# Threshold arithmetic moved from ScalarE to GpSimd in a top-p graph attention kernel; two tiles' passes take turns; arms of a branch exchanged

**Profile.** How to read it: one execution, slowest core, us unless ns; L and a number is a source line. 1 busy time by engine, 2 the same in 40 slices (tenths; PEclk the granted TensorE clock), 3 DMA queues, 4 the chain that set the end, 5 groups by cost and what they waited for, 6 DMA issues and landing times.

```text
span 2575.8 us, 44043 instructions
## 1 busy us (share of the span) xinstructions
PE 2045.4 (79%) x15407; PEld 1790.3 (70%) x15407; DVE 2011.0 (78%) x3784; ACT 1853.4 (72%) x2917; POOL 776.0 (30%) x1525
## 2 busy tenths in 40 slices
PE   3659999999998996178877887788488792899998
PEld 1338888878877894067766776677377791888888
DVE  3498888798879831688788878888987734999996
ACT  3578788887888733999988788788488621666665
POOL 0124333353335301333433442543234301111110
PEclk9679999999999997589989899899789895999999
DMA  2102222222222232012333243233233336445451
GB/s 57 41 19 90 90 90 95 92 91 87 93 94 75 93 121 79 2 52 69 65 77 74 75 79 77 73 77 76 38 77 75 95 95 199 173 182 201 174 191 62
DMA packets 73984, 235.88 MB, mean 92 GB/s; under 512 B 11377, under 2 KB 52209, under 8 KB 53233
## 3 DMA queue, kind: packets, MB, share of 16 engines
q1 hardware_dynamic: 72560, 231.61, 30.1%
q10 hardware_dynamic: 1152, 1.05, 0.2%
HBM read 220.30 MB, written 12.34 MB: 90 GB/s over the span
## 4 chain that ended last, share of the span: by engine, by line
PE 42%; ACT 20%; DVE 13%; issue 10%; DMA 6%; DVEq 4%; ACTq 4%; POOL 1%; POOLq 0%; SPq 0%
PE ps_lg L1461 5%; PE ps_tp L1507 5%; PE ps_a L1532 5%; ACT unread L752 4%; PE ps_a L1517 4%; PE ps_r L1658 4%; PE ps_a L1658 4%; PE ps_r L1517 4%; PE ps_r L1532 4%; DMA adj_ring<-in_adjt 3%; ACT e_ring L719 3%; PE ps_lg L1647 3%; DVE cand L1137 2%; ACT at_ring L824 2%; DVE e_ring L1055 2%
## 5 line engine op out<-in xcount | busy, mean ns | idle before, releaser
L824 ACT COPY at_ring<-ps_tp 128x512 f32<-128x512 f32 x512 | 288.8, 578 | 290.2 <-PE ps_tp L1507 285.6
L1461 PE MATMUL ps_lg<-k_t,q_cur 64*128 64x512 f32 x1024 | 291.9, 693 | 188.3 <-DVE e_ring L1055 173.8
L752 ACT ACTIVATE unread<-e_ring,minus,rate 128x4096 uint8<-128x4096 f32 x108 | 410.6, 3802 | 5.0 <-issue 0.6
L1507 PE MATMUL ps_tp<-ident,e_ring 128*128 128x128 f32 x1728 | 281.7, 289 | 112.6 <-ACT at_ring L824 112.3
L1055 DVE TENSOR_SCALAR_CACHE_REDUCE e_ring<-ps_lg 128x2048 f32<-128x2048 f32 x108 | 247.5, 2291 | 121.1 <-PE ps_lg L1461 114.9
L1137 DVE MAX8 cand<-w_buf 128x8 f32<-128x256 f32 x1024 | 340.1, 410 | 0.1
L1507 PEld LDWEIGHTS ps_tp<-ident,e_ring 128*128 128x128 f32 x1728 | 208.6, 148 | 181.8 <-ACT at_ring L824 136.1
L1461 PEld LDWEIGHTS ps_lg<-k_t,q_cur 64*128 64x128 f32 x1024 | 98.4, 206 | 293.7 <-DVE e_ring L1055 177.7
L541 POOL TENSOR_SCALAR tgt<-zrow 128x1 f32<-128x1 f32 x64 | 124.2, 1941 | 576.7 <-ACT e_ring L719 449.5
L1130 DVE SCALAR_TENSOR_TENSOR w_buf<-e_ring,hi 128x4096 f32<-128x4096 f32 x54 | 242.2, 4485 | 59.4 <-ACT hi L815 53.8
L1256 DVE SCALAR_TENSOR_TENSOR e_ring<-e_ring,vst 128x4096 f32<-128x4096 f32 x49 | 217.9, 4483 | 89.9 <-issue 89.9
(11 more groups left out here) (360 smaller groups left out, 4833.7 us busy)
## 6 DMA issues: line engine op xcount, KB each, us to landing
adj_ring<-in_adjt SPq DMA_DIRECT2D x128, 1024.0 KB, 5.3
e_ring<-in_adj SPq DMA_DIRECT2D x16, 2048.0 KB, 7.7
adj_ring<-in_adj SPq DMA_DIRECT2D x16, 2048.0 KB, 7.6
q_cur<-q_scratch SPq DMA_DIRECT2D x64, 64.0 KB, 2.3
z_scratch<-z_out SPq DMA_DIRECT2D x16, 128.0 KB, 1.7
k_t<-z_scratch SPq DMA_DIRECT2D x16, 128.0 KB, 2.1
k_t<-in_x SPq DMA_DIRECT2D x16, 128.0 KB, 2.3
x_scratch<-k_t SPq DMA_DIRECT2D x16, 128.0 KB, 6.8
```

The source lines that it names most:

```text
L752: sc.activation(unread[:], exps_of(T), (ACT.Relu, ACT.Sign)[kind], bias=minus1[:], scale=rate[:, k:k + 1], accum_out=sums[:, k, kind:kind ...
L824: sc.copy(at_ring[:, i % 4, :], ps_tp[:, use % 2, :]).then_inc(tp_out, 1)
L1461: mm = t_.matmul(ps_lg[:, u, 512 * c:512 * c + 512], q_cur[rows, g % 2, P * j:P * j + P], k_t[rows, col:col + 512], start=True, stop=True)
L1507: mm = t_.transpose(bank[:, P * i:P * i + P], exps_of(T)[:, P * blk:P * blk + P], ident[:])
```

**Timings so far.**

| | before |
|---|---|
| time, median of 3 | 2570.0 us |
| profiled execution: its own time / its span | 2577.59 us / 2575.8 us |
| mean granted TensorE clock | 0.909 |
| TensorE busy | 2045.4 us (79%) |
| VectorE busy | 2011.0 us (78%) |
| ScalarE busy | 1853.4 us (72%), 2917 instructions |
| GpSimd busy | 776.0 us (30%), 1525 instructions |

**Task.**

```python
h = maximum(layernorm(x), 0)
R = adj + eye(N);  R = R / R.sum(-1)
Xf = Xa = h;  Z = 0
for n in range(2):
    logits = (Xa @ W1.T @ W2.T) @ (Xa @ W3.T).T
    probs = softmax(logits, axis=-1)
    # top-p 0.9: of each row keep the largest entries while the sum ahead of them is under 0.9
    keep_sorted = cs - sp < 0.9            # sp: sorted probs, cs: their cumulative sum
    A = probs * mask;  A = A / A.sum(-1)
    Xf = R @ Xf;  Xa = A @ Xa
    Z = Z + Xf @ U1[n].T + Xa @ U2[n].T
x = x + layernorm(h + Z) * ln_g + ln_b
# then one graph attention layer over adj > 0, on maximum(layernorm(x), 0)
```

**Change tried.** On GpSimd, `top_of`, `guess`, `aim`, `shortfall`, `steps`, `parts` and `border` now hold the arithmetic on one column that ScalarE did in `exps`, `guess`, `found`, `second` and `border2`; ScalarE keeps the exponentials, one logarithm and the passes over the tile. A logarithm and an exponential that made a reciprocal became a power of -1 on GpSimd. `work` has a new order, in which the passes of the pair's tiles a and b alternate and the last ones of tile b fall into the next pair. TensorE's logits and VectorE's `recips`, `take_in` and `under` shift by a few places, and the branch of VectorE has `keep` in its first arm. Not shown: the buffers, constants and semaphores.

```diff
...
-            def target(T):
-                one = slice(T % 4, T % 4 + 1)
-                pool.wait_ge(ex_done, T + 1)
-                pl.tensor_scalar(tgt[:, one], zrow[:, one], TOP_P, None, ALU.mult)
-                pl.drain()
-                pl.tensor_tensor(rest[:, one], zrow[:, one], tgt[:, one], ALU.subtract)
-
-            def density(n, T):
+                pl.drain()
+
+
+            def top_of(T):
+                k = T % 4
+                one = slice(k, k + 1)
+                pool.wait_ge(lg_copied, 2 * T + 2)
+                pl.tensor_scalar(nmax[:, one], mx[:, k, 0:1], mx[:, k, 1:2], -1.0, ALU.max, ALU.mult
+                                 ).then_inc(top_ready, 1)
+                pl.drain()
+                pl.tensor_scalar(shift[:, one], nmax[:, one], -1.0, nmean[:, one], ALU.mult, ALU.add)
+                pl.tensor_scalar(base[:, one], nmax[:, one], nmean[:, one], poly[:, k, 0:1], ALU.subtract, ALU.add)
+                pl.drain()
+
+            def guess(n, T):
                 k = T % 4
                 one, part = slice(k, k + 1), poly[:, k, :]
-                pool.wait_ge(ell_ready, T + 1)
+                pool.wait_ge(lnz_ready, T + 1)
+                pl.tensor_scalar(ell[:, one], lnz[:, one], shift[:, one], None, ALU.add)
+                pl.drain()
                 if n:
-                    pl.tensor_scalar(p_a[:, 0:1], ell[:, one], part[:, 7:8], part[:, 6:7], ALU.mult, ALU.add)
+                    pl.tensor_scalar(p_g[:, 0:1], ell[:, one], part[:, 3:4], part[:, 2:3], ALU.mult, ALU.add)
+                    pl.tensor_scalar(p_g[:, 1:2], ell[:, one], part[:, 7:8], part[:, 6:7], ALU.mult, ALU.add)
                     pl.drain()
-                    pl.tensor_scalar(p_a[:, 1:2], p_a[:, 0:1], ell[:, one], part[:, 5:6], ALU.mult, ALU.add)
+                    pl.tensor_scalar(p_g[:, 2:3], p_g[:, 0:1], ell[:, one], part[:, 1:2], ALU.mult, ALU.add)
+                    pl.tensor_scalar(p_g[:, 3:4], p_g[:, 1:2], ell[:, one], part[:, 5:6], ALU.mult, ALU.add)
                 else:
-                    pl.tensor_scalar(p_a[:, 1:2], ell[:, one], part[:, 6:7], part[:, 5:6], ALU.mult, ALU.add)
-                pl.drain()
-                pl.tensor_scalar(lrho[:, one], p_a[:, 1:2], ell[:, one], part[:, 4:5], ALU.mult, ALU.add
+                    pl.tensor_scalar(p_g[:, 2:3], ell[:, one], part[:, 2:3], part[:, 1:2], ALU.mult, ALU.add)
+                    pl.tensor_scalar(p_g[:, 3:4], ell[:, one], part[:, 6:7], part[:, 5:6], ALU.mult, ALU.add)
+                pl.drain()
+                pl.tensor_scalar(level[:, one], p_g[:, 2:3], ell[:, one], base[:, one], ALU.mult, ALU.add
+                                 ).then_inc(level_ready, 1)
+                pl.tensor_scalar(lrho[:, one], p_g[:, 3:4], ell[:, one], part[:, 4:5], ALU.mult, ALU.add
                                  ).then_inc(lrho_ready, 1)
-
-            def shortfall(n, T):
-                k = T % 4
-                one = slice(k, k + 1)
+                pl.tensor_scalar(tgt[:, one], zrow[:, one], TOP_P, None, ALU.mult)
+                pl.drain()
+                pl.tensor_tensor(rest[:, one], zrow[:, one], tgt[:, one], ALU.subtract)
+
+
+            def aim(n, T):
+                one = slice(T % 4, T % 4 + 1)
                 pool.wait_ge(rate_ready, T + 1)
-                pl.tensor_tensor(p_a[:, 2:3], tgt[:, one], rate[:, one], ALU.mult)
-                pl.tensor_scalar(level_d[:, one], level[:, one], LIFT[n], None, ALU.add)
+                pl.tensor_tensor(p_s[:, T % 2:T % 2 + 1], tgt[:, one], rate[:, one], ALU.mult)
                 if n:
                     pl.tensor_scalar(level_n[:, one], level[:, one], -1.0, None, ALU.mult)
                     pl.tensor_tensor(unrate[:, one], rate[:, one], minus1[:], ALU.pow)
                 pl.drain()
-                pl.tensor_scalar(p_a[:, 3:4], p_a[:, 2:3], -(N / 2 + (0.0 if n else AIM[0])), None, ALU.add)
-                pl.drain()
-                pool.wait_ge(pc_done, 2 * T + 1)
-                pl.tensor_tensor(short[:, one], p_a[:, 3:4], sums[:, k, 0:1], ALU.subtract).then_inc(short_ready, 1)
-
-            def second_parts(T):
+                pl.tensor_scalar(short[:, one], p_s[:, T % 2:T % 2 + 1], -(N / 2 + (0.0 if n else AIM[0])), None, ALU.add)
+                pl.drain()
+
+            def shortfall(T):
                 k = T % 4
                 one = slice(k, k + 1)
+                pool.wait_ge(pc_done, 2 * T + 1)
+                pl.tensor_tensor(short[:, one], short[:, one], sums[:, k, 0:1], ALU.subtract)
+                pl.drain()
+
+            def steps(n, T):
+                k = T % 4
+                one = slice(k, k + 1)
+                pool.wait_ge(irho_ready, T + 1)
+                pool.wait_ge(pc_done, 2 * T + 2)
+                pl.tensor_scalar(lack[:, one], sums[:, k, 1:2], -0.5, short[:, one], ALU.mult, ALU.add)
+                if n == 0:
+                    pl.tensor_scalar(p_m[:, 0:1], sums[:, k, 1:2], -BUMP, BUMP * (2 * FEW + 1.0 - N), ALU.mult, ALU.add)
+                pl.drain()
+                pl.tensor_scalar(step[:, one], lack[:, one], irho[:, one], -REACH, ALU.mult, ALU.max)
+                if n == 0:
+                    pl.tensor_scalar(lift[:, one], p_m[:, 0:1], 0.0, level[:, one], ALU.max, ALU.add)
+                pl.drain()
+                sign = 1.0 if n else -1.0
+                pl.tensor_scalar(slope[:, one], step[:, one], sign * BEND[n], sign, ALU.mult, ALU.add
+                                 ).then_inc(step_ready, 1)
+                pl.drain()
+
+            def parts(T):
+                k = T % 4
+                one = slice(k, k + 1)
+                pl.tensor_tensor(fall[:, one], step[:, one], slope[:, one], ALU.mult)
+                pl.tensor_scalar(half_n[:, one], sums[:, k, 1:2], 0.5, None, ALU.mult)
+                pl.drain()
+                pl.tensor_scalar(p_m[:, 1:2], fall[:, one], 0.0, 2.0, ALU.is_le, ALU.mult)
+                pl.tensor_tensor(level1[:, one], level[:, one], fall[:, one], ALU.subtract)
+                pl.drain()
+                pl.tensor_scalar(sign_m[:, one], p_m[:, 1:2], -1.0, None, ALU.add)
+                pl.drain()
+                pl.tensor_tensor(p_m[:, 2:3], fall[:, one], sign_m[:, one], ALU.mult)
+                pl.drain()
+                pl.tensor_scalar(p_m[:, 3:4], irho[:, one], PRIOR, p_m[:, 2:3], ALU.mult, ALU.subtract)
+                pl.drain()
+                pl.tensor_scalar(p_m[:, 4:5], p_m[:, 3:4], 0.5, None, ALU.mult)
                 pool.wait_ge(rate1_ready, T - NT + 1)
-                pl.tensor_tensor(p_b[:, 0:1], rate1[:, one], unrate[:, one], ALU.mult)
-                pl.tensor_scalar(p_b[:, 1:2], move[:, one], 0.0, 2.0, ALU.is_ge, ALU.mult)
-                pl.tensor_scalar(level1_d[:, one], level_d[:, one], move[:, one], None, ALU.add)
-                pl.tensor_scalar(half_n[:, one], sums[:, k, 1:2], 0.5, None, ALU.mult)
-                pl.drain()
-                pl.tensor_scalar(sign_m[:, one], p_b[:, 1:2], -1.0, None, ALU.add)
-                pl.tensor_scalar(p_b[:, 4:5], p_b[:, 0:1], 0.5, 0.5, ALU.mult, ALU.add)
-                pl.tensor_tensor(p_b[:, 2:3], lack[:, one], p_b[:, 0:1], ALU.mult)
-                pl.drain()
-                pl.tensor_tensor(p_b[:, 3:4], move[:, one], sign_m[:, one], ALU.mult)
-                pl.tensor_scalar(p_b[:, 2:3], p_b[:, 2:3], -AIM[1], None, ALU.add)
-                pl.drain()
-                pl.tensor_scalar(p_b[:, 3:4], irho[:, one], PRIOR, p_b[:, 3:4], ALU.mult, ALU.add)
-                pl.drain()
-                pl.tensor_tensor(mid_w[:, one], p_b[:, 4:5], p_b[:, 3:4], ALU.mult)
-                pl.tensor_tensor(lack_w[:, one], p_b[:, 2:3], p_b[:, 3:4], ALU.mult).then_inc(parts_ready, 1)
+                pl.tensor_tensor(p_m[:, 5:6], rate1[:, one], unrate[:, one], ALU.mult)
+                pl.drain()
+                pl.tensor_scalar(mid_w[:, one], p_m[:, 5:6], 1.0, p_m[:, 4:5], ALU.add, ALU.mult)
+                pl.tensor_tensor(p_m[:, 0:1], lack[:, one], p_m[:, 5:6], ALU.mult)
+                pl.drain()
+                pl.tensor_scalar(lack_w[:, one], p_m[:, 0:1], -AIM[1], p_m[:, 3:4], ALU.add, ALU.mult)
+                pl.drain()
+
+            def border(T):
+                k = T % 4
+                one = slice(k, k + 1)
+                pool.wait_ge(pc2_done, T - NT + 1)
+                pl.tensor_scalar(p_c[:, 0:1], sums2[:, one], -0.5, half_n[:, one], ALU.mult, ALU.add)
+                pl.tensor_scalar(p_c[:, 1:2], sums2[:, one], -BUMP, BUMP * (2 * FEW + 1.0 - N), ALU.mult, ALU.add)
+                pl.drain()
+                pl.tensor_scalar(p_c[:, 2:3], p_c[:, 0:1], sign_m[:, one], PRIOR, ALU.mult, ALU.add)
+                pl.tensor_scalar(p_c[:, 3:4], p_c[:, 0:1], mid_w[:, one], lack_w[:, one], ALU.mult, ALU.add)
+                pl.tensor_scalar(lift[:, one], p_c[:, 1:2], 0.0, level1[:, one], ALU.max, ALU.add)
+                pl.drain()
```

(298 more changed lines are left out.)

17 lines of the change are left out of this document (7 added, 10 removed).

**Estimate beforehand.** TensorE was taken to bound the first step; in the second, TensorE, VectorE and ScalarE wait in a ring, with VectorE becoming the limit. Gains of 60 and 16 us: 2570 - 76 = 2494, say 2495 us, range 2425 to 2570.

**Outcome.** Slower: a run takes 6.4% more time than it did.

The changed kernel takes 2736.0 us (2730.53 to 2741.85, 4 runs) against 2572.1 us for the kernel before (4 runs), a ratio of 1.0642 with an interval of 1.0626 to 1.0657: 164 us slower. The profiled execution took 2741.85 us, its span is 2740.0 us.

What follows compares the result with a forecast made beforehand.

Steps and rivals of the forecast that it cites:

- some 20 small ScalarE instructions per tile go: Second step: small ScalarE instructions of 0.29 to 0.39 us each leave, estimated 14 us per pair; about half in the first.
- TensorE then waits less for ScalarE's copies: Second step: copies feeding TensorE come earlier, logits too; TensorE's wait for them was 63.5 us over 750 us.
- VectorE becomes the limit: Second step: VectorE's own work stays; of roughly 10 us idle per pair 4 us come back, 60 us over 16 pairs.
- the first step can gain little: First step: TensorE is busy 140.02 of 150 us, so at most 7% can be had.
- The 16 us put down for it: First step: expected gain of 1 us per pair over 16 pairs.
- GpSimd's stalls under VectorE's two-input passes: Between ScalarE's passes: moved one-column GpSimd instructions, 0.2 us alone, stall up to 4.5 us during VectorE's long two-tensor pass.
- the turns hide most of them: Between ScalarE's passes: passes taking turns should hide most of GpSimd's stalls of up to 4.5 us.
- The way to the other side: All 32 pairs: two 4.5 us stalls each, half unhidden, about 2714 us without gains; slower had chance 0.14.
- the expected gain: Both steps together: 76 us, from 60 us in the second and 16 us in the first.
- the branch gap stays or moves behind the kept tile: Second step, VectorE's branch: its gap, 17.9 us over 750 us and 11 pairs, was to remain or move.

**Why the prediction was wrong.**

The prediction said 2495 us, faster, with a chance of 0.14 for slower; the kernel became 164 us slower, 2736.0 against 2572.1 us.

The main cause is the new order of ScalarE's pieces in the second step, which makes the border value `hi` of both tiles of a pair too late for VectorE. For the second tile it stands behind a pass of 3.80 us over another tile; in one pair read closely GpSimd had its inputs 6.1 us earlier, and VectorE waits 4.93 us before 12 of the 16 second tiles. For the first tile it stands behind copies that wait for TensorE, which waits for a copy of VectorE's, and VectorE waits 5.6 to 9.0 us in every pair but the first; the next exponentials stand right behind it and need 4.48 and 2.29 us of VectorE's work after it. With the arithmetic left on GpSimd, and only these pieces and GpSimd's arithmetic for them moved earlier, the kernel took 2618.9 us: 117 of the 164 us came back. The second tile's value alone, one place earlier, brought 59 us. Of the 164 us, 144.5 us lie in the second step; the old order with the arithmetic on GpSimd lost 32.2 us there, the new order with the earlier border values 25.7 us.

- That some 20 small ScalarE instructions per tile go, and that TensorE then waits less for ScalarE's copies: right. ScalarE's busy time fell by 300.8 us, and over 750 us of the second step the wait for the copies went from 63.5 to 0.2 us.
- That VectorE becomes the limit and gets back 4 us of idle time per pair: this step failed. It priced what ScalarE no longer does and never followed where the border value comes in the new order; the wait for it, 16.8 us over 750 us of the second step before the change, was not in the sum. VectorE's idle time before the pass that reads it went from 59.4 to 202.8 us instead, and its busy time in a 150 us window of the second step from 126.48 to 111.39 us. Of TensorE the same window shows 93.93 us after 120.15 us, at a mean granted clock of 0.81 after 0.91. A logits matmul, which stands right behind the new waits, took 871 ns on average after 658 ns; how much of the loss is clock and how much wait was not separated.
- That the first step can gain little, since TensorE fills it: right as a bound. The 16 us put down for it did not come: a pair takes 52.8 us after 52.2 us (from the third to the fifteenth pair). The first step lost 18.6 us, and most of it is in its start: from the step's first marker to the first pass that reads `hi` it is 64.95 us after 47.61 us, 17.3 us more. The pairs add some 8 us to that, and the end of the step gives 7 us back. In the start GpSimd makes the first maximum behind the moments of the second pair, so ScalarE waits 10.30 us before the first exponentials, and two passes of the second tile come ahead of the first border value. With the maximum put first, on top of the earlier border values, 19 us came back over both steps.
- That GpSimd's stalls under VectorE's two-input passes might cost time, but that the turns hide most of them: the stalls are real, 4.28 and 4.41 us on instructions of 0.3 us with the old order, and up to 4.46 us in the changed kernel. With the arithmetic on GpSimd but the old order, they and the hand-overs cost 114 us (2681.0 us), 69.6 us of it in the first step, where a pair took 56.7 us. With the turns the first step's pair is back at 52.8 us. There the turns hide them as forecast; in the second step they bring a larger wait of their own. The way to the other side, 2714 us, or 2638 us with the expected gain, gave its whole loss to the stalls, in all 32 pairs alike, while in the changed kernel 144.5 of the 164 us stand in the second step, and moving the border values took back most of them. That 2714 us lies near the measured time is luck.
- That the new order by itself costs nothing was assumed without being said. With the arithmetic left on ScalarE and only the order new, the kernel took 2913.48 us, 347 us more than before; so the arithmetic on GpSimd made the new order cheaper, and neither part alone was worth having.
- That the branch gap stays or moves behind the kept tile: wrong in part. It went from 89.9 to 22.4 us; but exchanging the arms alone gave a ratio of 0.9992 (0.9978 to 1.0005), so those 67.5 us were no time of the kernel.

With the border values earlier and GpSimd's first maximum ahead of the second pair's moments, the kernel was still 30 us slower than before (2599.7 against 2569.2 us). How much of these 30 us is stalls and hand-overs, how much the longer start of each step's first pair, and how much the shifted places of TensorE's and VectorE's work, was not tried.

**What to carry to other kernels.**

When pieces of work on an in-order engine get new places, follow each value that another engine waits for from where its inputs are ready to where it is computed, and from there to its reader and to what that reader releases; busy time freed on the engine says nothing of it. A value that starts another engine's long pass belongs ahead of a pass of one's own, and neither behind a copy nor directly ahead of work that waits for that other engine. Where a releaser in the profile is a short instruction that had waited long itself (0.31 us after 11.24 us), look one step further back before blaming its engine.

**What the runs showed of the hardware.**

The gap of VectorE between reading the branch value and the first pass of the arm was 3.2 us on average where the arm came second (89.9 us in 28 pairs) and 0.8 us where it came first (22.4 us), with the same passes on either side of it. No run here separates what makes up that gap.
